# A selective-scan kernel: the broadcast rows of C come to SBUF by DMA from DRAM, issued by ScalarE

## The chip, the core and the metric

The kernel runs on one core of a Trainium2 chip. The metric is the device time of one execution in microseconds; the median of three runs counts. TensorE (PE), VectorE (DVE), ScalarE (ACT), GpSimd (POOL) and SyncE (SP) each work through their own instructions in order and meet only at semaphores, which this kernel sets and waits for by hand.

## What is computed

Nine layers of a vision state-space block run on x of shape (4, 32, 32, 192), then one convolution block at the end. Nearly all of the time goes into the selective scan of a layer, which the reference writes as

```python
def step(h, inp):
    u_t, d_t, B_t, C_t = inp
    h = jnp.exp(d_t[..., None] * A) * h + (d_t * u_t)[..., None] * B_t[:, :, None, :]
    return (h, jnp.einsum('bkdn,bkn->bkd', h, C_t))
```

over L = 1024 positions, for K = 4 directions, 384 channels and N = 16 states. B and C are the same for every channel: one row of 1024 numbers for each direction and state. What concerns us is the last factor: the state h of one n, [384 channels, positions], is multiplied by the row of C of that n and summed over n.

## The kernel before

**Tiling.** A batch entry and a layer are one pass of the outer loops (4 x 9 = 36 passes, called layers below). In a layer the scan has eight *stages* kh: four directions times two halves of 512 positions. A stage has four *bodies* i, a body four states n (called n 0 to n 3 of the body), and each n three channel tiles d of 128 channels. So a body has 12 steps s = 3n + d. Stages with an even kh start a direction: POOL saves the last column of h into `carry` (L962); stages with an odd kh start from it.

**One state n** goes through the engines like this. PE spreads the row of B over 128 partitions by a matmul with a selection matrix into the PSUM bank `BB` (`row_b`, L314). DVE multiplies `du` by it into the buffer `hb[n]` (`times_b`, L750, 1536 columns). ACT makes the decay factors of each step, exp(delta * a), into one of three PSUM banks (L574, waits until the scan three steps before is done). DVE scans, three times 512 columns (L763). POOL multiplies `hb[n]` in place by `crep[n]`, the row of C on all partitions (L966). PE sums the product into `Y0` (L356, identity matmul).

**The row of C before.** PE spreads it with the same kind of matmul as B, into the PSUM bank `CB` (`row_c`, L320); ACT copies it to the SBUF buffer `crep`, one of four slots (`copy_c`, L555), after POOL is done with that slot (`hc_done`). The copy for n + 2 stands behind the third exp of n; for the third n of a body (s == 8) it stands ahead of that exp.

**The unit.** Beside the scan, the engines prepare a quarter of the next stage's `delta` in each body. PE makes raw values in the same bank `CB` (L294), ACT takes the absolute value (L524, after exp 10) and the relu (L527, after exp 11), later an exp and a log (L531, L535, after exps 0 and 1 of the next body). POOL puts it together: three instructions after its product of n 0 (L894, L896, L899), and L905 and three L916 after its product of n 1. The absolute value waits until L905 of the unit before is done (`delta_ready`). The last stage has no unit.

**Order.** All of it is written out by hand, in `scan_body` of each engine. In the first body of a stage ACT stores the sums of the stage before into y after exp 6 (`store_y`, L547), and PE loads y back into `Y0` (L349).

Of the kernel before, what the change touches and what calls it, by code (L numbers as in the profile page):

```python
# [47 lines left out]
LAYER_G = IN_G + OUT_G + UP_G + DOWN_G  # L48
TAIL_G = NH + DT * NH + CT * NH
FREE_A, FREE_B, FREE_H, FREE_C = 3, 1, 4, 4  # L50
TAPS_V = 7
CONV_V = TAPS_V + 1
CONV_P = 1 + 2 * (8 - TAPS_V)
# [19 lines left out]
                            ("sel2", 64), ("sel2b", 4)])  # L73


def build_program(nc, x_in, w_in, w_scan, w_out, w_tail, c_f32, c_bf16, out, depth):
    iters_ln = 3 * depth + 1
    with ExitStack() as ctx:
        def sb(name, shape, dt=F32):
# [2 lines left out]
        def sem(name):  # L82
            return ctx.enter_context(nc.semaphore(name))
# [71 lines left out]
        def stage(kh):  # L155
            k = kh // NH
            j = kh % NH if k < 2 else NH - 1 - kh % NH
            return k, j, k % 2 == 1, k >= 2
# [19 lines left out]
        v_ready, v_abs, v_relu, v_exp, v_w1, v_ln = sem("v_ready"), sem("v_abs"), sem("v_relu"), sem("v_exp"), sem("v_w1"), sem("v_ln")  # L178
        v_step, v_sum, v_delta, v_du = sem("v_step"), sem("v_sum"), sem("v_delta"), sem("v_du")
        hi_ready, r_ready, mid_ready, parts_ready = sem("hi_ready"), sem("r_ready"), sem("mid_ready"), sem("parts_ready")  # L180
        b_ready, c_ready, c_copied = sem("b_ready"), sem("c_ready"), sem("c_copied")
        exp_done, mult_done, scan_done, hc_done, acc_done = sem("exp_done"), sem("mult_done"), sem("scan_done"), sem("hc_done"), sem("acc_done")
        y_evac, carry_saved = sem("y_evac"), sem("carry_saved")
        u_ready, u_abs, u_relu, u_exp, u_w1, u_ln = sem("u_ready"), sem("u_abs"), sem("u_relu"), sem("u_exp"), sem("u_w1"), sem("u_ln")
# [44 lines left out]
        def _(pe):  # L229
# [26 lines left out]
            with pe.Fori(0, B) as b:  # L256
                with pe.Fori(0, depth) as l:
# [48 lines left out]
                                  xd[DTS:DTS + R + 1, 0, 0:HALF], start=True, stop=True).then_inc(v_ready, 1)  # L306
                    pe.wait_ge(hi_ready, (it + 1) * (K * NH))
                    unit(1, 0)
                    pe.wait_ge(u_relu, ONE + it * US + 1)
                    pe.wait_ge(parts_ready, ONE + it * K + K)  # L310

                    def row_b(kh, n, gn):
# [1 line left out]
                        pe.matmul(ps[:, BB, :], sel[:, bass.ds(n, 1), :].rearrange("p a m -> p (a m)"),  # L314
                                  parts[:, stage(kh)[0], stage(kh)[1] * HALF:(stage(kh)[1] + 1) * HALF],
                                  start=True, stop=True).then_inc(b_ready, 1)

                    def row_c(kh, n, gn):
                        pe.wait_ge(c_copied, ONE + gn)
                        pe.matmul(ps[:, CB, :], sel[:, bass.ds(n + N, 1), :].rearrange("p a m -> p (a m)"),  # L320
                                  parts[:, stage(kh)[0], stage(kh)[1] * HALF:(stage(kh)[1] + 1) * HALF],
                                  start=True, stop=True).then_inc(c_ready, 1)

                    def scan_body(kh, i, first, last):
                        k, j, by_columns, _ = stage(kh)
                        gb = it * BODIES_L + kh * BODIES + i
                        gu = it * US + kh * BODIES + i

                        on_kh, on_i = (kh + 2, 0) if last else (kh + 1, i + 1)
                        for m in range(BODY):  # L330
                            gn = gb * BODY + m

                            def ahead(row, far):

                                if last and m + far >= BODY:
                                    if kh + 1 < KH:
                                        row(kh + 1, m + far - BODY)
                                else:
                                    row(kh, i * BODY + m + far)
                            ahead(lambda s, n: row_b(s, n, gn + 3), 3)  # L340
                            if m == 1 and on_kh < KH:
                                pe.wait_ge(u_relu, ONE + gu + 2)
                            ahead(lambda s, n: row_c(s, n, gn + 4), 4)
                            if first and m == 0:

                                pe.wait_ge(y_ready, it * DT + DT)
                                pe.wait_ge(y_evac, ONE + it * (KH * DT) + kh * DT)
                                for d in range(DT):
                                    pe.matmul(ps[:, Y0 + d, :], ident, walk(y[:, d, :], by_columns, j),  # L349
                                              start=True, stop=False)  # L350
                            if m == 0 and on_kh < KH:
                                pe.wait_ge(c_copied, ONE + gn + 5)
                                unit(on_kh, on_i)
                            pe.wait_ge(hc_done, FREE_C + gn + 1)
                            for d in range(DT):
                                mm = pe.matmul(ps[:, Y0 + d, :], ident, hb[:, m, d, :],  # L356
                                               start=False, stop=last and m == BODY - 1)
                            mm.then_inc(acc_done, 1)


                    gn0 = it * BODIES_L * BODY
                    row_c(0, 0, gn0)
                    row_c(0, 1, gn0 + 1)
                    row_b(0, 0, gn0)
                    row_c(0, 2, gn0 + 2)
                    row_b(0, 1, gn0 + 1)
                    row_c(0, 3, gn0 + 3)
                    row_b(0, 2, gn0 + 2)
                    for kh in range(KH):
                        scan_body(kh, 0, True, False)  # L370
# [60 lines left out]
        def _(act):  # L431
            act.sem_inc(y_evac, ONE)
            act.sem_inc(xc_ready, ONE)
            act.sem_inc(u_relu, ONE)
            act.sem_inc(c_copied, ONE)

            def load_exp_and_log():

# [17 lines left out]
            with act.Fori(0, B) as b:  # L456
                with act.Fori(0, depth) as l:
# [35 lines left out]
                    def copy_rows(k):  # L493

                        for j in range(NH):
                            act.wait_ge(xd_summed, it * (K * NH) + k * NH + j + 1)
                            cols = slice(j * HALF, (j + 1) * HALF)
                            nc.scalar.activation(xd[:, k, cols], ps[:, k * NH + j, :], ACT.Identity, bias=one_row)
                            nc.scalar.activation(parts[:, k, cols], ps[:, k * NH + j, :], ACT.Identity, bias=one_row)\
                                .then_inc(hi_ready, 1)  # L500


                    copy_rows(0)
# [44 lines left out]
                                                 ps[:, Y0 + d, :].rearrange("p (a c) -> p a c", a=HR), ACT.Copy)\  # L548
                                .then_inc(y_evac, 1)

                    def copy_c(gn, q):

                        act.wait_ge(c_ready, gn + 1)
                        act.wait_ge(hc_done, gn + 1)
                        nc.scalar.activation(crep[:, q % BODY, :], ps[:, CB, :], ACT.Copy).then_inc(c_copied, 1)  # L555

                    def scan_body(kh, i, first, last):
                        k = stage(kh)[0]
                        gb = it * BODIES_L + kh * BODIES + i
                        gu = it * US + kh * BODIES + i  # L560


                        between = {}
                        if kh + 1 < KH:
                            between |= dict(zip(range(2), unit_steps(gu)[2:]))
                        if kh + 2 < KH or (kh + 2 == KH and not last):
                            between |= dict(zip((10, 11), unit_steps(gu + 1)[:2]))
                        for s in range(STEPS):
                            gs = gb * STEPS + s
                            q = s // DT + 2  # L570
                            if s == 8 and not (last and kh + 1 == KH and q >= BODY):
                                copy_c(gb * BODY + q, q)
                            act.wait_ge(scan_done, gs + 1)
                            nc.scalar.activation(ps[:, A0 + s % FREE_A, :], delta(kh)[:, s % DT, :], ACT.Exp,  # L574
                                                 scale=a_neg[:, bass.ds(k * N * DT + i * STEPS + s, 1)]).then_inc(exp_done, 1)
                            if s in between:
                                between[s]()
                            q = s // DT + 2
                            if s % DT == DT - 1 and s != 8 and not (last and kh + 1 == KH and q >= BODY):
                                copy_c(gb * BODY + q, q)  # L580
                            if s == 6 and first and kh > 0:
                                store_y(kh - 1)

                    act.wait_ge(a_ready, it + 1)
                    copy_c(it * BODIES_L * BODY, 0)
                    copy_c(it * BODIES_L * BODY + 1, 1)
                    for kh in range(KH):
                        if kh == 0:
                            act.wait_ge(v_delta, (it + 1) * DT)
                        else:  # L590
                            act.wait_ge(delta_ready, ONE + it * US + kh * BODIES)
                        scan_body(kh, 0, True, False)

                        with act.Fori(1, BODIES - (kh + 2 >= KH)) as i:
                            scan_body(kh, i, False, False)
                        if kh + 2 >= KH:
                            scan_body(kh, BODIES - 1, False, True)
                    store_y(KH - 1)


# [284 lines left out]
        def _(pool):  # L885
            pool.sem_inc(hc_done, FREE_C)
            pool.sem_inc(delta_ready, ONE)
            with pool.Fori(0, B) as b:
                with pool.Fori(0, depth) as l:
# [58 lines left out]
                    for kh in range(KH):  # L948
                        _, _, _, backwards = stage(kh)
                        with pool.Fori(0, BODIES) as i:  # L950
                            gb = it * BODIES_L + kh * BODIES + i
                            gu = it * US + kh * BODIES + i
                            for nn in range(BODY):
                                gn = gb * BODY + nn
                                pool.wait_ge(scan_done, FREE_A + DT * (gn + 1))
                                pool.wait_ge(c_copied, ONE + gn + 1)
                                if nn == 0 and kh + 1 < KH:
                                    pool.wait_ge(u_exp, gu + 1)
                                if kh % NH == 0:
# [99 lines left out]
```

## Time and profile before

| what | value |
|---|---|
| time, median of 3 runs | 32187.33 us (32176.66 to 32206.47) |
| the profiled execution's own time | 32222.07 us |
| its span in the trace | 32220.3 us |
| busy: DVE, PE, POOL, ACT | 85%, 77%, 73%, 50% of the span |
| mean granted TensorE clock | 0.875 |
| DMA | 174 MB in 32 ms, all of it issued by SP or instruction fetches |

Busy shares are averages over eight stages, a prologue and an epilogue of each layer. To find what sets the time, one takes one body in the steady part of a stage and follows who waits for whom in the timeline until the same instruction comes round again.

### The profile page before, as it was taken

The page shows a single profiled execution, that of the slowest core. Times are in us where ns is not written, and L with a number is a line of the kernel's source. Part 1 is how long each engine was busy: PE and PEld are TensorE (multiplying, and loading weights), DVE is VectorE, ACT ScalarE, POOL GpSimd, SP SyncE. Part 2 cuts the span into 40 slices and gives each one's busy share as a digit, 9 for nine tenths or more (in the row PEclk, how much of TensorE's full clock was granted, in tenths as well). Part 3 has the DMA queues.
Part 4 walks back from the last instruction along what each step waited for, and adds up shares of the span by engine and source line. Part 5 has one row for each costly group of instructions (what it writes and reads, how often), then busy time and mean ns, then how long its engine had stood idle before and what let it go on. Part 6 is the DMA issues. An engine that isn't in the chain of part 4 may idle for free.

```text
span 32220.3 us, 294660 instructions
## 1 busy us (share of the span) xinstructions
PE 24666.6 (77%) x54936; PEld 9880.1 (31%) x54936; DVE 27418.4 (85%) x21599; ACT 15973.4 (50%) x26324; POOL 23483.3 (73%) x14620
## 2 busy tenths in 40 slices
PE   7777777777777777777777777777777777777777
PEld 3333333333333333333333333333333333333333
DVE  9888888888988888888898888888889888888888
ACT  5544444444544444444455444444445544444444
POOL 8777777777877777777687777777778777777777
PEclk8888888888888888888888888888888888888888
DMA  0000000000000000000000000000000000000000
GB/s 9 6 6 6 6 6 6 6 5 1 8 6 6 6 6 6 6 6 5 7 5 4 6 6 6 6 6 6 5 5 7 4 6 6 6 6 6 6 5 2
DMA packets 18536, 174.30 MB, mean 5 GB/s; under 512 B 1952, under 2 KB 2080, under 8 KB 7200
## 3 DMA queue, kind: packets, MB, share of 16 engines
q1 hardware_dynamic: 17312, 160.46, 1.4%
q8 instruction: 466, 7.63, 0.1%
q14 instruction: 758, 6.21, 0.1%
HBM read 157.31 MB, written 3.15 MB: 5 GB/s over the span
## 4 chain that ended last, share of the span: by engine, by line
issue 39%; POOL 27%; PE 15%; DVE 10%; ACT 7%; POOLq 1%; ACTq 1%; DVEq 0%
POOL hb L966 11%; PE ps L356 11%; DVE hb L763 7%; POOL u_w L894 4%; ACT ps L574 4%; DVE hb L750 4%; POOL u_w L896 3%; POOL work L905 3%; POOL hb L931 2%; PE ps L320 2%; PE ps L349 1%; ACT u_r L527 1%; POOL hb L942 1%; POOL work L947 1%; POOL carry L962 1%
## 5 line engine op out<-in xcount | busy, mean ns | idle before, releaser
L966 POOL TENSOR_TENSOR hb<-hb,crep 128x1536 f32<-128x1536 f32 x4608 | 15857.9, 3446 | 1762.3 <-DVE hb L763 1563.8
L356 PE MATMUL ps<-hb,cst 128*128 128x512 f32 x27648 | 14820.0, 679 | 383.6 <-POOL hb L966 360.2
L574 ACT ACTIVATE ps<-work,a_neg 128x512 f32<-128x512 f32 x13824 | 9436.6, 688 | 4031.8 <-DVE hb L763 3934.2
L763 DVE TENSOR_TENSOR_SCAN hb<-ps,hb 128x512 f32<-128x512 f32 x6912 | 7998.0, 1205 | 774.1 <-ACT ps L574 753.0
L763 DVE TENSOR_TENSOR_SCAN hb<-ps,carry,hb 128x512 f32<-128x512 f32 x6912 | 8404.3, 1265 | 255.7 <-ACT ps L574 172.2
L750 DVE TENSOR_TENSOR hb<-work,ps 128x1536 f32<-128x1536 f32 x4608 | 7970.3, 1730 | 374.9 <-PE ps L314 181.1
L356 PEld LDWEIGHTS ps<-hb,cst 128*128 128x128 f32 x27648 | 5846.1, 217 | 6756.2 <-issue 5617.3
L555 ACT ACTIVATE crep<-ps 128x512 f32<-128x512 f32 x4608 | 2720.5, 590 | 3341.6 <-PE ps L320 3184.4
L320 PE MATMUL ps<-parts,sel 128*128 128x512 bf16 x4608 | 1901.0, 413 | 2665.5 <-ACT u_r L527 2370.7
L314 PE MATMUL ps<-parts,sel 128*128 128x512 bf16 x4608 | 1837.3, 399 | 2681.4 <-DVE hb L750 2672.2
L931 POOL TENSOR_TENSOR hb<-xvp,win 128x1024 f32<-128x1024 f32 x216 | 562.0, 2620 | 3992.0 <-ACT xvp L479 3992.0
L524 ACT ACTIVATE u_e<-ps 128x384 f32<-128x384 f32 x1008 | 494.3, 490 | 3952.6 <-POOL work L905 3827.2
L314 PEld LDWEIGHTS ps<-parts,sel 128*128 128x128 bf16 (+1 forms) x4608 | 461.1, 100 | 5281.2 <-issue 2905.6
L294 PE MATMUL ps<-xd,wscan 13*128 (+1 forms) x6048 | 1107.6, 324 | 770.7 <-ACT crep L555 549.9
L320 PEld LDWEIGHTS ps<-parts,sel 128*128 128x128 bf16 (+1 forms) x4608 | 453.8, 98 | 3955.0 <-issue 2480.7
L916 POOL TENSOR_TENSOR work<-work,xc x3024 | 1399.6, 491 | 248.4 <-POOL work L905 248.4
L894 POOL TENSOR_SCALAR u_w<-u_e 128x384 f32<-128x384 f32 x1008 | 1510.1, 1498 | 6.2
L285 PE MATMUL ps<-xc,wscan 128*128 128x512 f32 x1728 | 1186.5, 856 | 287.2 <-ACT xc L490 287.1
L349 PE MATMUL ps<-y,cst 128*128 128x512 f32 x1728 | 1304.0, 903 | 96.3 <-ACT y L547 96.2
L294 PEld LDWEIGHTS ps<-xd,wscan 13*128 13x128 f32 x6048 | 883.7, 216 | 1346.0 <-issue 847.3
L791 DVE SCALAR_TENSOR_TENSOR x<-ps,wout,x 96x512 f32<-96x512 f32 x144 | 107.6, 747 | 1389.6 <-PE ps L253 1389.6
L942 POOL TENSOR_TENSOR hb<-hb 128x512 f32<-128x512 f32 x108 | 211.0, 1954 | 1433.1 <-DVE hb L730 1433.1
(117 smaller groups left out, 18692.7 us busy)
## 6 DMA issues: line engine op xcount, KB each, us to landing
wout<-w_out SPq DMA_DIRECT2D x36, 1641.0 KB, 7.0
wscan<-w_scan SPq DMA_DIRECT2D x36, 1638.0 KB, 6.7
win<-w_in SPq DMA_DIRECT2D x36, 785.0 KB, 4.4
x<-x_in SPq DMA_DIRECT2D x4, 768.0 KB, 5.5
out<-x SPq DMA_DIRECT2D x4, 768.0 KB, 4.3
wscan<-w_tail SPq DMA_DIRECT2D x4, 756.5 KB, 4.2
sel<-c_bf SPq DMA_DIRECT2D x1, 1024.0 KB, 5.6
cst<-c_f SPq DMA_DIRECT2D x1, 192.5 KB, 2.5
```

The source lines that it names most:

```text
L294: mm = pe.matmul(ps[:, CB, d * UC:(d + 1) * UC], dtw[DTS:DTS + R + 1, k * DI + d * 128:k * DI + (d + 1) * 128], xd[DTS:DTS + R + 1, k, bas ...
L314: pe.matmul(ps[:, BB, :], sel[:, bass.ds(n, 1), :].rearrange("p a m -> p (a m)"), parts[:, stage(kh)[0], stage(kh)[1] * HALF:(stage(kh)[1] ...
L320: pe.matmul(ps[:, CB, :], sel[:, bass.ds(n + N, 1), :].rearrange("p a m -> p (a m)"), parts[:, stage(kh)[0], stage(kh)[1] * HALF:(stage(kh ...
L349: pe.matmul(ps[:, Y0 + d, :], ident, walk(y[:, d, :], by_columns, j), start=True, stop=False)
L356: mm = pe.matmul(ps[:, Y0 + d, :], ident, hb[:, m, d, :], start=False, stop=last and m == BODY - 1)
L555: nc.scalar.activation(crep[:, q % BODY, :], ps[:, CB, :], ACT.Copy).then_inc(c_copied, 1)
L574: nc.scalar.activation(ps[:, A0 + s % FREE_A, :], delta(kh)[:, s % DT, :], ACT.Exp, scale=a_neg[:, bass.ds(k * N * DT + i * STEPS + s, 1)] ...
L750: dve.tensor_tensor(hb[:, nn, :, :], du(kh), spread(ps[:, BB, :], DT), ALU.mult)\
L763: dve.tensor_tensor_scan(h, a, h, first, ALU.mult, ALU.add).then_inc(scan_done, 1)
L894: pool.tensor_scalar(u_w[:, :, :], u_e[:, :, :], 1.0, -1.0, ALU.add, ALU.add).then_inc(u_w1, 1)
L916: mult = pool.tensor_tensor(du(kh)[:, d, bass.ds(i * UC, UC)].rearrange("p (a c) -> p a c", a=rows), delta(kh)[:, d, bass.ds(i * UC, UC)]. ...
L966: pool.tensor_tensor(hb[:, nn, :, :], hb[:, nn, :, :], spread_c(crep, nn), ALU.mult)\
```

## The change

A DRAM tensor `c_rows` of [4 directions, 16 states, 1024] is added. After ACT has copied the projections of a direction k to `xd` (`copy_rows`), it waits for its own copies and issues a DMA of the 16 rows of C (partitions 48 to 63 of `xd[:, k]`) to `c_rows[k]`. In the scan ACT no longer copies from PSUM: `copy_c` waits for `hc_done` and issues a DMA of one row of 512 numbers, with a partition step of zero, to all 128 partitions of a `crep` slot. POOL waits on one semaphore for each slot. PE's `row_c` is gone, and with it its waits; PE's unit waits for the relu of the unit before.

`copy_c` also stands elsewhere: behind the first exp of n, not behind its third. It still fetches the row of n + 2.

```diff
@@ PE, scan_body
                             ahead(lambda s, n: row_b(s, n, gn + 3), 3)
-                            if m == 1 and on_kh < KH:
-                                pe.wait_ge(u_relu, ONE + gu + 2)
-                            ahead(lambda s, n: row_c(s, n, gn + 4), 4)
...
                             if m == 0 and on_kh < KH:
-                                pe.wait_ge(c_copied, ONE + gn + 5)
+                                pe.wait_ge(u_relu, ONE + gu + 1)
                                 unit(on_kh, on_i)
@@ ACT, copy_rows
                                 .then_inc(hi_ready, 1)
+                        act.wait_ge(hi_ready, it * (K * NH) + (k + 1) * NH)
+                        act.dma_start(c_rows[k], xd[C_ROW:C_ROW + N, k, :]).then_inc(c_stored, 16)
@@ ACT
-                    def copy_c(gn, q):
-
-                        act.wait_ge(c_ready, gn + 1)
+                    def copy_c(kh, n, gn, q):
+
+                        k, j = stage(kh)[:2]
                         act.wait_ge(hc_done, gn + 1)
-                        nc.scalar.activation(crep[:, q % BODY, :], ps[:, CB, :], ACT.Copy).then_inc(c_copied, 1)
+                        act.dma_start(crep[:, q % BODY, :], c_rows[k, bass.ds(n, 1), j * HALF:(j + 1) * HALF]
+                                      .to_broadcast([128, HALF])).then_inc(c_copied[q % BODY], 16)
@@ ACT, scan_body
                             gs = gb * STEPS + s
-                            q = s // DT + 2
-                            if s == 8 and not (last and kh + 1 == KH and q >= BODY):
-                                copy_c(gb * BODY + q, q)
                             act.wait_ge(scan_done, gs + 1)
                             nc.scalar.activation(ps[:, A0 + s % FREE_A, :], delta(kh)[:, s % DT, :], ACT.Exp,
                                                  scale=a_neg[:, bass.ds(k * N * DT + i * STEPS + s, 1)]).then_inc(exp_done, 1)
                             if s in between:
                                 between[s]()
-                            q = s // DT + 2
-                            if s % DT == DT - 1 and s != 8 and not (last and kh + 1 == KH and q >= BODY):
-                                copy_c(gb * BODY + q, q)
+                            if s % DT == 0:
+                                q = s // DT + FAR_C
+                                if not (last and q >= BODY):
+                                    copy_c(kh, i * BODY + q, gb * BODY + q, q)
+                                elif kh + 1 < KH:
+                                    copy_c(kh + 1, q - BODY, gb * BODY + q, q)
                             if s == 6 and first and kh > 0:
                                 store_y(kh - 1)
...
                     act.wait_ge(a_ready, it + 1)
+                    act.wait_ge(c_stored, 16 * (it + 1) * K)
@@ POOL
-                                pool.wait_ge(c_copied, ONE + gn + 1)
+                                pool.wait_ge(c_copied[nn], 16 * (gb + 1))
```

On ACT, from the first exp of the loop's body to the first row of C, before. L574 is the exp of a step, L531 and L535 are the exp and the log of the unit, L555 is the copy of the row of C:

```order
L574 ACTIVATE ps<-work,a_neg 128x512
L530 ISA
L531 ACTIVATE u_e<-u_e 128x384 [waits u_abs]
L573 REGISTER_ALU
L574 ISA [waits scan_done]
L574 ACTIVATE ps<-work,a_neg 128x512
L535 ACTIVATE u_l<-u_e,one_t 128x384 [waits u_exp]
L573 REGISTER_ALU
L574 ISA [waits scan_done]
L574 ACTIVATE ps<-work,a_neg 128x512
L553 ISA
L555 ACTIVATE crep<-ps 128x512 [waits hc_done,c_ready]
```

And the same place now, up to the second exp (L562 is the exp of a step, L545 the row of C):

```order
L562 ACTIVATE ps<-work,a_neg 128x512
L520 ISA
L521 ACTIVATE u_e<-u_e 128x384 [waits u_abs]
L544 ISA
L545 ISA [waits hc_done]
L545 DMA crep<-c_rows 128x512
L561 REGISTER_ALU
L562 ISA [waits scan_done]
L562 ACTIVATE ps<-work,a_neg 128x512
```

The row of C with its wait for POOL has moved from behind the third exp to ahead of the second.

On PE, at n 1 of the loop's body, before: the row of B (L314), the row of C (L320), the sum of the product (L356):

```order
L314 ISA [waits mult_done]
L314 MATMUL ps<-parts,sel 128x512
L342 ISA
L320 ISA [waits c_copied,u_relu]
L320 MATMUL ps<-parts,sel 128x512
L356 MATMUL ps<-hb,cst 128x512 [waits hc_done]
L356 MATMUL ps<-hb,cst 128x512 x2
```

And now (L316 the row of B, L349 the sum):

```order
L316 ISA [waits mult_done]
L316 MATMUL ps<-parts,sel 128x512
L347 REGISTER_ALU
L349 MATMUL ps<-hb,cst 128x512 [waits hc_done]
L349 MATMUL ps<-hb,cst 128x512 x2
```

The wait for ACT's relu no longer stands ahead of the sum.

## Rows read from the trace of the kernel before

**Rows 1.** Page, part 1: busy us (share of span) xinstructions, by engine.

```profile
PE 24666.6 (77%) x54936; PEld 9880.1 (31%) x54936; DVE 27418.4 (85%) x21599; ACT 15973.4 (50%) x26324; POOL 23483.3 (73%) x14620
```

**Rows 2.** Timeline, POOL, one layer: first products of stages 0 and 7.

```profile
3665.20 3.44 POOL L966 TENSOR_TENSOR hb<-hb,crep 128x1536 f32<-128x1536 f32 x1
...
4275.59 3.44 POOL L966 TENSOR_TENSOR hb<-hb,crep 128x1536 f32<-128x1536 f32 x1 [0.35 <-DVE hb L763]
```

**Rows 3.** Timeline (start, us, instruction, idle before), POOL, body of an even stage.

```profile
4057.91 3.45 POOL L966 TENSOR_TENSOR hb<-hb,crep 128x1536 f32<-128x1536 f32 x1
...
4065.28 3.43 POOL L966 TENSOR_TENSOR hb<-hb,crep 128x1536 f32<-128x1536 f32 x1
4068.67 0.99 POOL L905 TENSOR_TENSOR work<-u_r,u_l 128x384 f32 x1
...
4071.37 3.46 POOL L966 TENSOR_TENSOR hb<-hb,crep 128x1536 f32<-128x1536 f32 x1
...
4079.55 3.44 POOL L966 TENSOR_TENSOR hb<-hb,crep 128x1536 f32<-128x1536 f32 x1
```

**Rows 4.** Timeline, ACT and DVE, the same body and the next one's start.

```profile
4069.76 0.49 ACT L524 ACTIVATE u_e<-ps 128x384 f32<-128x384 f32 x1 [4.46 <-POOL work L905]
4070.15 0.69 ACT L574 ACTIVATE ps<-work,a_neg 128x512 f32<-128x512 f32 x1
4070.87 1.22 DVE L763 TENSOR_TENSOR_SCAN hb<-ps,hb 128x512 f32<-128x512 f32 x1 [1.38 <-ACT ps L574]
...
4073.33 0.68 ACT L574 ACTIVATE ps<-work,a_neg 128x512 f32<-128x512 f32 x1
4073.77 2.34 DVE L763 TENSOR_TENSOR_SCAN hb<-ps,hb 128x512 f32<-128x512 f32 x2
...
4076.02 1.73 DVE L750 TENSOR_TENSOR hb<-work,ps 128x1536 f32<-128x1536 f32 x1
4077.67 3.44 DVE L763 TENSOR_TENSOR_SCAN hb<-ps,hb 128x512 f32<-128x512 f32 x3
```

**Rows 5.** Timeline, PE and DVE, a slower body (stage 2).

```profile
3896.66 0.60 PE L320 MATMUL ps<-parts,sel 128*128 128x512 bf16 x1 [3.10 <-ACT u_r L527]
3897.06 5.32 PE L356 MATMUL ps<-hb,cst 128*128 128x512 f32 x6
...
3902.74 1.75 DVE L750 TENSOR_TENSOR hb<-work,ps 128x1536 f32<-128x1536 f32 x1 [1.36 <-PE ps L314]
```

**Rows 6.** Groups by line: xcount, busy us, mean ns, idle before.

```profile
L555 ACT ACTIVATE crep<-ps 128x512 f32<-128x512 f32 x4608 | 2720.5, 590 | 3341.6 <-PE ps L320 3184.4 <-POOL hb L966 151.6
```

**Rows 7.** Timeline, SP's queue: two DMA issues, one after the other.

```profile
2.98 0.36 SPq L208 DMA_DIRECT2D win<-w_in  x1
3.81 0.33 SPq L214 DMA_DIRECT2D wscan<-w_scan  x1
```

**Rows 8.** Timeline, POOL and DVE, body of an odd stage.

```profile
3774.56 3.44 POOL L966 TENSOR_TENSOR hb<-hb,crep 128x1536 f32<-128x1536 f32 x1 [1.50 <-DVE hb L763]
...
3787.70 6.85 POOL L966 TENSOR_TENSOR hb<-hb,crep 128x1536 f32<-128x1536 f32 x2
...
3790.43 2.46 DVE L763 TENSOR_TENSOR_SCAN hb<-ps,carry,hb 128x512 f32<-128x512 f32 x2
...
3796.05 3.44 POOL L966 TENSOR_TENSOR hb<-hb,crep 128x1536 f32<-128x1536 f32 x1 [1.50 <-DVE hb L763]
```

**Rows 9.** Timeline, ACT and PE, first body of a stage: y.

```profile
4016.04 2.85 ACT L547 ACTIVATE y<-ps 128x512 f32<-128x512 f32 x3 [0.30 <-PE ps L356]
...
4018.94 4.31 PE L349 MATMUL ps<-y,cst 128*128 128x512 f32 x6 [0.51 <-ACT y L547]
```

**Rows 10.** Waits of the whole run, prologue: us in total, times, longest.

```profile
POOL hb L942 <- DVE hb L730: 1433.1, 108, 38.6
```

**Rows 11.** DMA issues: xcount, KB each, median us from issue to landing.

```profile
win<-w_in SPq DMA_DIRECT2D x36, 785.0 KB, 4.4
...
cst<-c_f SPq DMA_DIRECT2D x1, 192.5 KB, 2.5
```

More of the change, by code:

```diff
@@ L50 @@
 FREE_A, FREE_B, FREE_H, FREE_C = 3, 1, 4, 4
+FAR_C = 2
+C_ROW = 32 + N
 TAPS_V = 7
@@ L73, with build_program @@
                             ("sel2", 64), ("sel2b", 4)])
-def build_program(nc, x_in, w_in, w_scan, w_out, w_tail, c_f32, c_bf16, out, depth):
+def build_program(nc, x_in, w_in, w_scan, w_out, w_tail, c_f32, c_bf16, out, c_rows, depth):
     iters_ln = 3 * depth + 1
@@ L180, in build_program @@
         hi_ready, r_ready, mid_ready, parts_ready = sem("hi_ready"), sem("r_ready"), sem("mid_ready"), sem("parts_ready")
-        b_ready, c_ready, c_copied = sem("b_ready"), sem("c_ready"), sem("c_copied")
+        b_ready, c_stored = sem("b_ready"), sem("c_stored")
+        c_copied = [sem(f"c_copied{q}") for q in range(BODY)]
         exp_done, mult_done, scan_done, hc_done, acc_done = sem("exp_done"), sem("mult_done"), sem("scan_done"), sem("hc_done"), sem("acc_done")
@@ L308, in _ @@
                     unit(1, 0)
-                    pe.wait_ge(u_relu, ONE + it * US + 1)
                     pe.wait_ge(parts_ready, ONE + it * K + K)
@@ L316, in row_b @@
                                   start=True, stop=True).then_inc(b_ready, 1)
[L318 to L322, printed above, removed]
                     def scan_body(kh, i, first, last):
@@ L361, in _ @@
                     gn0 = it * BODIES_L * BODY
-                    row_c(0, 0, gn0)
-                    row_c(0, 1, gn0 + 1)
                     row_b(0, 0, gn0)
-                    row_c(0, 2, gn0 + 2)
                     row_b(0, 1, gn0 + 1)
-                    row_c(0, 3, gn0 + 3)
                     row_b(0, 2, gn0 + 2)
@@ L434, in _ @@
             act.sem_inc(u_relu, ONE)
-            act.sem_inc(c_copied, ONE)
             def load_exp_and_log():
@@ L584, in _ @@
                     act.wait_ge(a_ready, it + 1)
-                    copy_c(it * BODIES_L * BODY, 0)
-                    copy_c(it * BODIES_L * BODY + 1, 1)
+                    act.wait_ge(c_stored, 16 * (it + 1) * K)
+                    for q in range(FAR_C):
+                        copy_c(0, q, it * BODIES_L * BODY + q, q)
                     for kh in range(KH):
@@ L592, in _ @@
                         scan_body(kh, 0, True, False)
-                        with act.Fori(1, BODIES - (kh + 2 >= KH)) as i:
+                        with act.Fori(1, BODIES - 1) as i:
                             scan_body(kh, i, False, False)
-                        if kh + 2 >= KH:
-                            scan_body(kh, BODIES - 1, False, True)
+                        scan_body(kh, BODIES - 1, False, True)
                     store_y(KH - 1)
@@ L1055 @@
     out = nc.dram_tensor("out", (B, CP, CT, L), F32, kind="ExternalOutput").ap()
-    build_program(nc, *args, out, depth)
+    c_rows = nc.dram_tensor("c_rows", (K, N, L), F32, kind="Internal").ap()
+    build_program(nc, *args, out, c_rows, depth)
     got = _run(nc, [arrays], core_ids=[0]).results[0]["out"]
```

## The prediction, made before the changed kernel had run

> **What bounds the kernel now.** I read the busy shares first: DVE 85%, POOL 73%, ACT 50% [rows 1]. None is full, so something goes round between them. Then I took one layer in the timeline: from the first product of stage 0 to the first of stage 7 it takes 4275.59 - 3665.20 = 610.4 us for 28 bodies [rows 2], 21.8 us each. That is 610.4 x 36 = 21,974 of 32,222 us, and these 28 bodies are the ones with a unit. Then I followed one body of an even stage from POOL's product of n 0 to the same product of the next body, 79.55 - 57.91 = 21.64 us (times without their thousands) [rows 3]:
>
> - POOL works without a pause: product of n 0, three unit instructions, product of n 1, L905, which ends at 68.67 + 0.99 = 69.66, 11.75 us after the start [rows 3].
> - ACT has waited 4.46 us for that. L524 starts 0.10 us later, exp 11 0.39 after it, and DVE's last scan 0.72 after that, at 70.87, having waited 1.38 [rows 4].
> - DVE goes on: times_b, two scans, times_b, scan. POOL's next product starts 8.68 us after DVE's last scan did [rows 3, 4].
>
> 11.75 + 0.10 + 0.39 + 0.72 + 8.68 = 21.64: the circle closes. It runs POOL, ACT, DVE, POOL, and it contains neither a copy of C nor the matmul that makes it. What the reader should see is the wait in ACT: every exp queued behind L524 waits with it.
>
> PE lengthens some bodies. At n 1 it waits for ACT's relu (3.10 us in one body), only then sums n 1 (5.32 us there), and DVE's times_b waits 1.36 us for the row of B behind it [rows 5]. This is why the mean is 21.8 and not what the two steady bodies give, (16 x 21.64 + 12 x 21.49) / 28 = 21.58 [rows 3, 8].
>
> **The change, part by part.**
>
> *Removed.* 4608 copies of 590 ns on ACT [rows 6] and as many matmuls on PE. ACT is half idle; on the circle these save nothing. The relu's wait on PE goes too: its worth is the lengthening above, 610.4 - (16 x 21.64 + 12 x 21.49) = 6.3 us a layer, if nothing else becomes late.
>
> *Moved.* Here lies the cost. The fetch for the third n (slot 2) stands behind the first exp of a body and waits until POOL is done with slot 2, the product of n 2 of the body before. Behind it on ACT stand the unit's log and exps 1, 2 and 3, so DVE's second scan waits for it. POOL's product of n 2 ends at 71.37 + 3.46 = 74.83, that is 16.92 us after the circle's start [rows 3]. Before, exp 1 started at 73.33 [rows 4], with POOL still in this product. Now, in the even stage:
>
> - ACT sees POOL's end after 0.10 us (the latency by which L524 followed L905) and issues the DMA. No row shows an issue on ACT; on SP one takes 0.33 us, and the spacing of two issues with a wait between them is 0.83 [rows 7]. From below the bound is nothing, if the queue goes on at once. I take 0.33, the issue itself, as nearest. Exp 1 starts at 75.26, the scan 0.72 later [rows 4] at 75.98. A gain is excluded: an issue can't give time back.
> - The two scans took 2.34 [rows 4], so one is 1.17 and the second ends at 77.15. Before it ended at 76.11, and POOL's product started 3.44 us after that [rows 3, 4]. Now it starts at 80.59.
> - The body is 22.68 us, 1.04 more. In the old circle this delay would have been needed at 69.66; the new one, POOL's three products and units in a row, one exp, two scans and a times_b, is simply longer.
>
> In the odd stage the two products of n 2 and n 3 take 6.85 together, so n 2 ends at 87.70 + 3.43 = 91.13; + 0.10 + 0.33 + 0.72 = 92.28; the scan of 1.23 ends at 93.51 against 92.89, and POOL follows 3.16 after it [rows 8]: 96.67. The body is 22.11 against 21.49, 0.62 more.
>
> A layer's 28 bodies are 16 in even and 12 in odd stages: 16 x 22.68 + 12 x 22.11 = 628.2 us against 610.4, which already has the gain on PE in it. 17.8 x 36 = **+641 us**.
>
> The other three fetches of a body have cover. The one at n 2 waits for the product of n 0 (over 3.45 us after the start) and exp 7 is needed later than that; the one at n 3 waits for the product of n 1 and ends at 68.71 + 0.43 = 69.14, so exp 10 reaches DVE at 69.86 and the scans of steps 10 and 11 run to about 72.2, where the last one ended at 72.09 before [rows 3, 4]. This 0.1 us lies in the slack that the longer circle opens. In the last stage POOL has no unit, its products end early, and nothing is late.
>
> *First bodies.* Storing y now stands behind a fetch that waits for the product of n 0: it starts 3.45 + 0.43 = 3.9 us after that product, ends (2.85 long) at 6.7, and PE's loading of y (4.31) at 11.1 [rows 3, 9]. PE then has a unit and a sum (up to 5.32 [rows 5]) ahead of the row of B that DVE needs 72.09 - 57.91 = 14.2 us after the start [rows 3, 4]. In the three even stages after the first this may be late, by nothing up to 2.5 us (11.1 + 5.32 + 0.3 for a row of B, less 14.2). I take 1.0: 3 x 36 x 1.0 = **+108**.
>
> *Added in the prologue.* Four stores of C a layer. The first two lie where ACT idles for PE. The other two stand in the chain to `delta`, at 0.10 + 0.33 each; POOL waits at the end of it, 1433 us in the run [rows 10]. Taken as 1 us a layer, **+36**, between nothing and twice that.
>
> *The transfers.* A fetch is 256 KB. Transfers of 192.5 and 785 KB took 2.5 and 4.4 us to land [rows 11]; the row is needed some 19 us after the issue (from 75 to POOL's product of n 2 at 80.6 + 13.5), so a landing of 3 us is hidden. That 128 reads go to one and the same row of DRAM no row here shows.
>
> *The skill, weighed.* On SP an issue takes 0.33 us where the landing takes 2.5 to 4.4 [rows 7, 11]. The Trainium skill, page "DMA: Bandwidth & Descriptors", section "Issuing engines are not separate DMA queues", holds that the sequencer's time for an issue is usually small against the DMA; by that rule one would leave it out and get 0.33 x 28 x 36 = 333 us less. The rows agree on the ratio, but in this kernel the landing is covered and the issue is not, so I keep it.
>
> The same page, section "Anatomy of one DMA — SWDGE (gpsimd) path", says that a semaphore wait is done by the issuing sequencer before dispatch, and not by the DMA engines. No row here shows a wait of ACT for its own DMA issue; L524 shows that ACT's queue stands behind any wait [rows 4].
>
> **Sum.** 641 + 108 + 36 = +785 us. The profiled execution took 32,222 us, 35 above the median of 32,187; against the median: 32,187 + 785 = **32,970 us**, 2.4% slower.
>
> **Rivals.**
>
> 1. *The moved wait is covered, and PE's relief shows.* If POOL were through with n 2 about 1.1 us earlier in the circle, ACT would pass the fetch without a stop, the old circle would bound every body, and the 6.3 us a layer come as a gain: -227 + 36 gives 32,000 us, faster by 0.6%. Against it: POOL works from n 0 to n 2 without a gap, and its instructions are untouched [rows 3]. For it: only that exp 1 could be served while DVE is still late for another reason.
> 2. *The two cancel.* A part of the wait hidden, about 0.2 us a body left: within 64 us of 32,187.
> 3. *The transfers bound.* Reading one row 128 times might be far slower than distinct rows. It decides from 22.68 / 4 = 5.7 us for each transfer, when they don't overlap. At 8 us a body takes 32: 1152 x (32 - 21.8) = +11,750 us, near 43,900. For it: nothing but the missing row; against it: [rows 11], two transfers of which the larger is three times this one.
>
> **How the numbers follow.** The forecast, with its unknown sizes, gets 0.82; rival 1 0.08, rival 2 0.04, rival 3 0.06. Lower end: issue at nothing (-333), no late first bodies (-108), no prologue (-36): +308, 32,495. Upper end: issue at 0.83 (+504), first bodies at 2.5 (+162), prologue doubled (+36): +1487, 33,674. The range 32,480 to 33,700 holds the forecast's 0.82. Within 0.2% (64 us) is what a measurement here can't tell from no change. Faster 0.08, same 0.04, slower 0.88.
>
> **What would show it.** In the trace after: DVE's idle time moves from the last scan of a body (behind L524) to the second scan of a body, about 1 us, released by the exp behind the fetch. A body takes 22.7 us in even and 22.1 in odd stages; POOL's pause before the product of n 0 grows to match. ACT's longest waits are for POOL's product. The wait of PE for the relu is gone, and with it DVE's waits for the row of B. The issue on ACT's queue shows its own price. The prediction is wrong if exp 1 doesn't follow POOL's product of n 2, if POOL ever waits for a landing of `crep`, or if bodies stay at 21.6.

## The result, and the profile after

The changed kernel takes 33,381.4 us (median of 4 runs, 33,354.9 to 33,401.6), the kernel before 32,182.0 (32,163.9 to 32,206.5): slower by 1199 us, ratio 1.0372 with a 95% interval of 1.0354 to 1.039. The forecast was 32,970, +785. The profiled execution is the shortest of the four: its span is 33,353.1 us, 1132.8 more than that of the kernel before, whose profiled execution took 32,222.07 us, 40 above its median. The working below is between these two executions.

First the page of the changed kernel: span, busy time by engine, then the groups of DVE's times_b and of POOL's product, and the landing of the new transfers. L957 stands where L966 stood, L562 for L574, L754 for L763, L741 for L750, L885 for L894, L545 for the row of C.

```profile
span 33353.1 us, 279073 instructions
...
PE 24188.5 (73%) x50328; PEld 9511.6 (29%) x50328; DVE 27532.9 (83%) x21599; ACT 13600.2 (41%) x21716; POOL 23452.6 (70%) x14620
...
L957 POOL TENSOR_TENSOR hb<-hb,crep 128x1536 f32<-128x1536 f32 x4608 | 15826.1, 3438 | 2328.9 <-DVE hb L754 2130.0
...
L741 DVE TENSOR_TENSOR hb<-work,ps 128x1536 f32<-128x1536 f32 x4608 | 7962.9, 1728 | 253.8 <-POOL work L938 155.1
...
crep<-c_rows ACTq DMA_DIRECT2D x4608, 256.0 KB, 3.2
```

ACT has lost 2373 us of work against [rows 1], as it was meant to, and the program is slower. POOL does the same work in the same time, and DVE takes 115 us more for the same work. Both wait more. The landing takes 3.2 us, and among POOL's waits there is none for it.

The list of waits shows who waits instead. In the kernel before (us in total, times, longest):

```profile
POOL hb L966 <- DVE hb L763: 1563.8, 864, 3.8
...
DVE hb L763 <- ACT ps L574: 925.2, 972, 1.5
...
DVE hb L750 <- PE ps L314: 181.1, 295, 1.5
```

and in the changed kernel:

```profile
ACT ps L562 <- POOL hb L957: 8409.6, 3161, 5.3
...
POOL hb L957 <- DVE hb L754: 2130.0, 864, 4.2
...
DVE hb L754 <- ACT ps L562: 2062.2, 2176, 1.8
...
DVE hb L741 <- PE ps L316: 95.6, 171, 0.7
```

ACT's exps now wait for POOL's product, 8410 us that didn't exist. Most of it is idle time of an engine with time to spare. What reaches DVE is 2062.2 - 925.2 = 1137 us. DVE is also busy for 115 us more, as more of its scans stand alone, and its other waits are 119 us shorter, those for PE's row of B by 86. Together that is the 1133 us by which the span grew.

Where DVE waits has changed too. Before, the whole 925 us lay ahead of the last scan of a body. Now 1131 us lie ahead of scan 10, 669 ahead of scan 1, 214 ahead of scan 7 and 51 ahead of scan 11 (summed over the trace by the step of the scan, counted from 0, so that scan 1 is the second).

A body of an even stage, as in [rows 3, 4], here in stage 0 of the changed kernel (timeline: start, us, instruction, idle before and releaser):

```profile
3834.66 3.44 POOL L957 TENSOR_TENSOR hb<-hb,crep 128x1536 f32<-128x1536 f32 x1
...
3845.69 0.34 ACTq L545 DMA_DIRECT2D crep<-c_rows  x1
...
3846.23 0.69 ACT L562 ACTIVATE ps<-work,a_neg 128x512 f32<-128x512 f32 x1 [5.30 <-POOL hb L957]
...
3846.96 2.34 DVE L754 TENSOR_TENSOR_SCAN hb<-ps,hb 128x512 f32<-128x512 f32 x2 [1.83 <-ACT ps L562]
...
3848.26 3.44 POOL L957 TENSOR_TENSOR hb<-hb,crep 128x1536 f32<-128x1536 f32 x1
...
3850.97 1.22 DVE L754 TENSOR_TENSOR_SCAN hb<-ps,hb 128x512 f32<-128x512 f32 x1
...
3851.73 0.34 ACTq L545 DMA_DIRECT2D crep<-c_rows  x1
...
3852.18 0.69 ACT L562 ACTIVATE ps<-work,a_neg 128x512 f32<-128x512 f32 x1 [2.84 <-POOL hb L957]
...
3852.91 1.22 DVE L754 TENSOR_TENSOR_SCAN hb<-ps,hb 128x512 f32<-128x512 f32 x1 [0.71 <-ACT ps L562]
...
3857.58 3.44 POOL L957 TENSOR_TENSOR hb<-hb,crep 128x1536 f32<-128x1536 f32 x1
```

POOL's product of n 2 ends at 51.70, 17.04 us after the start (times without their thousands). The issue begins 0.03 later, exp 1 0.48 later, the second scan 0.73 after that, having left DVE idle for 0.71; it lasts 1.22, and 3.45 after its end the next body begins. 17.04 + 0.48 + 0.73 + 1.22 + 3.45 = 22.92 us. The two scans that were one piece in [rows 4] now stand apart, and this gap is the one that lies on the circle. The longer one, 1.83 us ahead of scan 10, is not: it stands behind the fetch of slot 1, which waits for the product of n 1, and DVE is through with all that follows from it 0.71 us before exp 1 lets it go on. As an estimate, without the gap of 0.71 the body would be 22.92 - 0.71 = 22.2 us, bound by that other fetch.

The starts of all 4608 products give the length of a body by stage, as a mean over the 36 layers (from the first product of body i to that of body i + 1):

```
                 i = 0   1      2      3       i = 0   1      2      3
stage 0 before   21.69  22.14  22.56  21.97    after  23.18  23.13  22.90  22.79
stage 1          21.49  21.48  21.48  21.58           22.69  22.58  22.34  22.46
stage 2          21.65  21.97  21.99  22.09           23.28  23.22  22.96  22.85
stage 3          22.20  21.48  21.48  21.58           23.69  22.47  22.21  22.34
stage 4          21.65  21.97  21.99  21.90           23.63  23.03  22.78  22.66
stage 5          21.50  21.49  21.49  21.59           22.71  22.67  22.42  22.53
stage 6          21.67  22.17  22.65  21.11           23.29  23.22  22.97  23.05
stage 7          21.03  20.99  20.99   -              22.47  20.99  20.99   -
```

The 28 bodies of stages 0 to 6 took 610.0 us and take 640.0: 30.0 x 36 = 1081 us of the 1133. The first body of stage 7 adds 1.44 x 36 = 52. The rest of a layer is as long as it was.

### The profile page after: what moved, and what is told of

It reads as the page before. It is cut to its first block, busy times and chain, and to the rows that moved or that the text cites. A ratio compares the mean times of both kernels' runs of the same rounds, so it can differ in the third digit from the quotient of the medians.

```text
span 33353.1 us, 279073 instructions
## 1 busy us (share of the span) xinstructions
PE 24188.5 (73%) x50328; PEld 9511.6 (29%) x50328; DVE 27532.9 (83%) x21599; ACT 13600.2 (41%) x21716; POOL 23452.6 (70%) x14620
## 4 chain that ended last, share of the span: by engine, by line
issue 42%; POOL 36%; DVE 10%; ACT 4%; PE 3%; POOLq 2%; ACTq 2%; DVEq 0%
POOL hb L957 20%; DVE hb L754 6%; POOL u_w L885 4%; DVE hb L741 4%; POOL u_w L887 3%; POOL work L896 3%; ACT ps L562 3%; POOL hb L922 2%; POOL work L907 2%; PE ps L342 1%; PE ps L349 1%; ACTq L545 1%; POOLq L907 1%; ACT u_l L525 1%; POOL carry L953 1%
## 5 line engine op out<-in xcount | busy, mean ns | idle before, releaser
L957 POOL TENSOR_TENSOR hb<-hb,crep 128x1536 f32<-128x1536 f32 x4608 | 15826.1, 3438 | 2328.9 <-DVE hb L754 2130.0
L349 PE MATMUL ps<-hb,cst 128*128 128x512 f32 x27648 | 15156.9, 692 | 1164.6 <-POOL hb L957 1154.9
L562 ACT ACTIVATE ps<-work,a_neg 128x512 f32<-128x512 f32 x13824 | 9354.1, 687 | 14282.2 <-POOL hb L957 8409.6
L754 DVE TENSOR_TENSOR_SCAN hb<-ps,hb 128x512 f32<-128x512 f32 x6912 | 8067.9, 1207 | 1409.1 <-ACT ps L562 1388.3
L754 DVE TENSOR_TENSOR_SCAN hb<-ps,carry,hb 128x512 f32<-128x512 f32 x6912 | 8465.2, 1267 | 760.1 <-ACT ps L562 673.9
L741 DVE TENSOR_TENSOR hb<-work,ps 128x1536 f32<-128x1536 f32 x4608 | 7962.9, 1728 | 253.8 <-POOL work L938 155.1
L349 PEld LDWEIGHTS ps<-hb,cst 128*128 128x128 f32 x27648 | 5739.3, 218 | 7940.2 <-issue 5814.1
L316 PE MATMUL ps<-parts,sel 128*128 128x512 bf16 x4608 | 1927.9, 418 | 6270.1 <-DVE hb L741 6004.2
L316 PEld LDWEIGHTS ps<-parts,sel 128*128 128x128 bf16 (+1 forms) x4608 | 461.0, 100 | 9642.8 <-issue 5520.6
L342 PE MATMUL ps<-y,cst 128*128 128x512 f32 x1728 | 1498.2, 1026 | 534.6 <-ACT y L537 534.6
L885 POOL TENSOR_SCALAR u_w<-u_e 128x384 f32<-128x384 f32 x1008 | 1507.0, 1495 | 6.5
L953 POOL COPY carry<-hb 128x3 f32 x2304 | 431.8, 187 | 1458.9 <-DVE hb L754 1458.9
L694 DVE SCALAR_TENSOR_TENSOR y<-xvp,win,y 128x1024 f32<-128x1024 f32 x648 | 1192.2, 1840 | 23.1
L890 POOL TENSOR_TENSOR u_r<-u_r,u_w 128x384 f32<-128x384 f32 x1008 | 1005.9, 998 | 161.0 <-POOL u_w L887 161.0
L887 POOL TENSOR_TENSOR u_w<-u_w,u_e 128x384 f32<-128x384 f32 x1008 | 1004.7, 997 | 84.1
```

Of the source, the lines that this page charges most:

```text
L349: mm = pe.matmul(ps[:, Y0 + d, :], ident, hb[:, m, d, :], start=False, stop=last and m == BODY - 1)
L741: dve.tensor_tensor(hb[:, nn, :, :], du(kh), spread(ps[:, BB, :], DT), ALU.mult)\
L754: dve.tensor_tensor_scan(h, a, h, first, ALU.mult, ALU.add).then_inc(scan_done, 1)
L885: pool.tensor_scalar(u_w[:, :, :], u_e[:, :, :], 1.0, -1.0, ALU.add, ALU.add).then_inc(u_w1, 1)
L887: pool.tensor_tensor(u_w[:, :, :], u_w[:, :, :], u_e[:, :, :], ALU.subtract).then_inc(u_lost, 1)
L957: pool.tensor_tensor(hb[:, nn, :, :], hb[:, nn, :, :], spread_c(crep, nn), ALU.mult)\
```

## The experiments

Theory A: the fetch's wait for POOL, moved ahead of exp 1, makes a longer circle, and this carries the loss. Rival B: the DMA costs it, by its traffic (B1) or by ACT's time for the issue (B2). The kernel before took 32,155 to 32,170 us beside these runs. TensorE's mean granted clock, 0.875 before and 0.864 now, is no third rival: run 8 is the slowest of all, at 0.882 to 0.884.

**1. The fetches back in the copies' places.**

```diff
                         for s in range(STEPS):
                             gs = gb * STEPS + s
+                            if s == 8:
+                                fetch(4)
                             act.wait_ge(scan_done, gs + 1)
...
-                            if s % DT == 0:
-                                q = s // DT + FAR_C
...
+                            if s % DT == DT - 1 and s != 8:
+                                fetch(s // DT + FAR_C)
```

`fetch(q)` calls `copy_c` for slot q just as the removed lines do.

> The changed kernel, but the fetches of C stand where the copies stood before (behind the third exp of each n; for the third n ahead of it). Theory A, the wait moved to ahead of exp 1 costs the time: the bodies fall back to the circle through L905, 21.6 us in even and 21.5 in odd stages, without the lengthening by PE; 36 layers x (640 - 604 + 1.4) us less than the changed kernel: 32,035 us (31,950 to 32,200), no slower than the kernel before. Rival B, the DMA itself costs it (4608 issues on ACT, 1.2 GB of traffic): 33,200 to 33,400, as the changed kernel.

32,046.2 us (32,031.4 to 32,050.3), ratio to before 0.9962 (0.9948 to 0.9976). The whole loss is gone, with all 4608 issues still on ACT and all the traffic still there. That speaks against B1, and against B2 as a price that an issue has wherever it stands. The 28 bodies take 605.2 us, and none but the first of stage 3 is above 21.8. The program is even 0.4% faster than before, by PE's relief: the idle time ahead of DVE's times_b is 204 us in its trace and 375 in that of the kernel before.

**2. Only the fetch of slot 2 back.**

```diff
-                            if s % DT == 0:
-                                q = s // DT + FAR_C
...
+                            if s in (2, 3, 6, 9):
+                                fetch(s // DT + FAR_C)
```

> The changed kernel, with only the fetch of slot 2 moved back to behind exp 2; those at exps 3, 6 and 9 stay. Theory A: the circle through POOL's product of n 2 is gone, and the next one comes to light, through the product of n 1 and the fetch behind exp 9: exp 10 reaches DVE at 10.8 + 0.5 to 0.75 + 0.72 us, 0.2 to 0.5 us a body over the circle through L905. 615 us for 28 bodies and late first bodies: 32,550 us (32,400 to 32,700). Rival B, the DMA itself: 33,200 to 33,400. A third reading, that each of the four fetches costs alike: about 33,080.

32,516.3 us (32,514.4 to 32,520.8), ratio 1.0109 (1.0092 to 1.0125). One fetch of four gives back 33,363 - 32,516 = 847 of the 1317 us between the changed kernel (33,363 in run 5) and run 1. The rest is what comes to light behind it, the wait for the product of n 1 ahead of exp 10 and the late first bodies: bodies of 22.1 and 22.0 us in the loop, 21.8 in straight code. In its trace DVE waits 1141 us ahead of scan 10 and no longer ahead of scan 1. So the longest wait of the changed kernel cost nothing there as long as the circle through slot 2 was the longer one.

**3. SP issues the fetches.**

```diff
@@ SP, layer loop, after the load of wout
+                    sp.wait_ge(c_stored, 16 * (it + 1) * K)
...
+                    for kh in range(KH):
+                        with sp.Fori(0, BODIES) as i:
+                            fetch_body(kh, i)
@@ fetch_body: for each of the four slots
+                        sp.wait_ge(hc_done, gn + 1)
+                        sp.dma_start(crep[:, q % BODY, :], c_rows[k, bass.ds(n, 1), j * HALF:(j + 1) * HALF]
+                                     .to_broadcast([128, HALF])).then_inc(c_copied[q % BODY], 16)
@@ ACT
-                                    copy_c(kh, i * BODY + q, gb * BODY + q, q)
...
```

> The changed kernel, with the same 4608 fetches, waits for POOL included, issued by SP in a loop of its own; ACT neither waits for POOL's products nor issues them. Theory A: the old circle without PE's lengthening, 32,035 us (31,950 to 32,150). Rival B1, the traffic of the fetches slows the engines: above 33,000. Rival B2, the price is ACT's time for the issue: also about 32,035, so this run tells A from B1 alone.

32,045.7 us (32,035.8 to 32,058.2), ratio 0.9964 (0.9949 to 0.9978), the time of run 1. The traffic costs nothing that these runs can tell.

**4. SP issues, ACT still waits.** As run 3, and `copy_c` on ACT is the wait alone:

```diff
                     def copy_c(kh, n, gn, q):
...
                         act.wait_ge(hc_done, gn + 1)
-                        act.dma_start(crep[:, q % BODY, :], ...
```

> SP issues the fetches as in the run sp_issue, but ACT still waits for POOL's products at the places of the changed kernel (behind exps 0, 3, 6 and 9), without issuing anything. Theory A: the wait carries most of the loss and the issue the rest. From POOL's end to exp 1 there would be 0.1 to 0.2 us in place of 0.48 (straight code) and 0.75 (loop), 13 us a layer less: 32,910 us (32,800 to 33,050). Rival B2, the issue is what costs: 32,000 to 32,200.

32,879.9 us (32,878.7 to 32,886.4), ratio 1.0221 (1.0204 to 1.0238). The wait alone, without an issue on ACT, costs 32,880 - 32,046 = 834 us over run 3; the issue adds 33,363 - 32,880 = 484. So the issue is far from free where it stands behind that wait; in run 1 ACT issues as often and pays nothing. From the timeline, in the loop:

```profile
4107.41 3.45 POOL L967 TENSOR_TENSOR hb<-hb,crep 128x1536 f32<-128x1536 f32 x1
...
4111.07 0.69 ACT L575 ACTIVATE ps<-work,a_neg 128x512 f32<-128x512 f32 x1 [1.61 <-POOL hb L967]
```

Exp 1 follows the product's end (10.86) by 0.21 us, at the upper end of what was expected.

**5. The changed kernel again,** beside runs 6 and 7.

> The changed kernel unchanged, on the chip of the three runs beside it, as the number to compare them with: 33,380 us (33,330 to 33,430).

33,363.5 us (33,358.2 to 33,412.1), ratio 1.0372 (1.0358 to 1.0386).

**6. ACT's middle loop written out.** Two fetches in the trace of the changed kernel, both in stage 1 and both behind exp 0: in the loop's body,

```profile
3893.51 6.85 POOL L957 TENSOR_TENSOR hb<-hb,crep 128x1536 f32<-128x1536 f32 x2
...
3897.15 0.35 ACTq L545 DMA_DIRECT2D crep<-c_rows  x1
...
3897.72 0.69 ACT L562 ACTIVATE ps<-work,a_neg 128x512 f32<-128x512 f32 x1 [2.55 <-POOL hb L957]
```

and in the last body, which is straight code:

```profile
3938.88 6.84 POOL L957 TENSOR_TENSOR hb<-hb,crep 128x1536 f32<-128x1536 f32 x2
...
3942.36 0.34 ACTq L545 DMA_DIRECT2D crep<-c_rows  x1
...
3942.81 0.69 ACT L562 ACTIVATE ps<-work,a_neg 128x512 f32<-128x512 f32 x1 [2.70 <-POOL hb L957]
```

Half of the pair is the product of n 2. It ends at 96.94 and 42.30; exp 1 follows after 0.78 in the loop and 0.51 in straight code. The issue itself is as long in both.

```diff
-                        with act.Fori(1, BODIES - 1) as i:
+                        for i in range(1, BODIES - 1):
                             scan_body(kh, i, False, False)
```

> The changed kernel, with ACT's loop over the two middle bodies written out. The forecast took 0.43 us from POOL's end to exp 1; the trace shows 0.48 in straight code and 0.75 in the loop. Theory: the 0.27 us more belong to the loop (the wait and the address stand as instructions of their own), and 14 of 28 bodies have them on the circle: 14 x 0.27 x 36 = 136 us less, 33,245 us (33,150 to 33,300). Rival: the 0.27 is covered by something else, or the longer code costs as much: 33,330 to 33,430.

33,273.9 us (33,249.8 to 33,293.1), ratio 1.0346 (1.0332 to 1.036): 90 us less than run 5, the two ranges apart. The mechanism holds; two thirds of its expected worth came. Most bodies that were in the loop are now as long as those that weren't (stage 4: 22.78 and 22.78), while two others are 0.2 to 0.3 longer than their like (stage 2 i = 0, 23.17; stage 3 i = 2, 22.50); why, wasn't tried.

**7. The store of y ahead of the fetch.**

```diff
+                            if s == 6 and first and kh > 0:
+                                store_y(kh - 1)
                             if s % DT == 0:
                                 q = s // DT + FAR_C
...
-                            if s == 6 and first and kh > 0:
-                                store_y(kh - 1)
```

> The changed kernel, with the store of y put ahead of the fetch behind exp 6, not behind it. Theory: the first bodies of the stages 3, 4 and 7, which store a stage that walks by columns, lose 1.2, 0.6 and 1.45 us since the store waits for POOL's product of n 0; the time comes back, 3.25 x 36 = 117 us less: 33,265 us (33,200 to 33,320). Rival: the long stores themselves are what is late there: 33,330 to 33,430.

33,257.4 us (33,246.3 to 33,274.7), ratio 1.0339 (1.0325 to 1.0353): 106 us less than run 5. The first bodies of stages 3, 4 and 7 fall from 23.69, 23.63 and 22.47 to 22.56, 23.07 and 20.98 us; they were late through the store's place.

**8. The kernel before, with its copy for slot 2 behind exp 0.** No DMA of C in it:

```diff
+                            if s == 0:
+                                copy_c(gb * BODY + 2, 2)
                             q = s // DT + 2
-                            if s % DT == DT - 1 and s != 8 and not (last and kh + 1 == KH and q >= BODY):
+                            if s % DT == DT - 1 and s not in (2, 8) and not (last and kh + 1 == KH and q >= BODY):
```

> The kernel before, no DMA in it, with one change: ACT's copy of the row of C of slot 2 stands behind the first exp of a body and not behind the third. Theory A, the place of the wait alone costs the time: POOL's product of n 2 (17.0 us), 0.1 to 0.2 us, a copy of 0.5 to 0.6, exp, two scans, times_b: 23.0 us in even and 22.5 in odd stages, 33,350 us (33,100 to 33,600). Rival B, the DMA costs it: 32,190 (32,100 to 32,300).

33,959.1 us (33,924.7 to 33,976.4), ratio 1.0554 (1.0538 to 1.057). It speaks for A and against B, since the place alone makes a kernel without DMA slow, but it lies 359 us above its range. One body of its timeline tells why (start, us, instruction, idle before; L555 is the copy, L968 the product, L765 the scan):

```profile
4083.41 0.53 PE L320 MATMUL ps<-parts,sel 128*128 128x512 bf16 x1 [4.71 <-ACT u_r L527]
...
4083.58 3.44 POOL L968 TENSOR_TENSOR hb<-hb,crep 128x1536 f32<-128x1536 f32 x1
...
4083.73 4.34 PE L356 MATMUL ps<-hb,cst 128*128 128x512 f32 x6
...
4088.12 0.38 PE L320 MATMUL ps<-parts,sel 128*128 128x512 bf16 x1
...
4088.54 0.60 ACT L555 ACTIVATE crep<-ps 128x512 f32<-128x512 f32 x1 [2.95 <-PE ps L320]
...
4089.75 1.22 DVE L765 TENSOR_TENSOR_SCAN hb<-ps,hb 128x512 f32<-128x512 f32 x1 [2.74 <-ACT ps L574]
```

POOL's product of n 2 ends at 87.02, but the copy starts at 88.54: it waits for PE's row of C, which stands behind the relu's wait and a sum of 4.34 us. Where PE is quick the bodies are as expected (stage 4, i = 0 to 2: 22.90, 22.87, 22.88; stage 5, i = 0: 22.51), elsewhere up to 24.9. So a copy in that place waits for the later of two engines, and the DMA spares it one of them.

**9. A test of the old circle, and a faster version.** Run 3 with the unit's absolute value behind exp 11:

```diff
-                            between |= dict(zip((10, 11), unit_steps(gu + 1)[:2]))
+                            absolute, positive = unit_steps(gu + 1)[:2]
+                            between[11] = lambda: (absolute(), positive())
```

> The run sp_issue with one more move: ACT takes the absolute value of the unit, which waits for POOL's L905, behind exp 11 and not ahead of it. Theory A says that the circle POOL, L905, absolute value, exp 11, DVE bounds the kernel before and the run sp_issue; without it DVE and POOL bound a body at about 21.0 us in place of 21.6: 28 x 0.6 x 36 = 600 us less than sp_issue, 31,450 us (31,250 to 31,750). Rival: the circle is a way of reading the trace and DVE's wait comes back elsewhere in the body: 31,950 to 32,100.

31,464.9 us (31,457.6 to 31,474.8), ratio 0.9784 (0.9767 to 0.98), 581 us less than run 3. In its groups DVE's scans have hardly a wait for ACT left:

```profile
L756 DVE TENSOR_TENSOR_SCAN hb<-ps,carry,hb 128x512 f32<-128x512 f32 x6912 | 8354.6, 1262 | 83.5 <-ACT ps L573 11.0 <-DVE hb L743 11.0
...
L756 DVE TENSOR_TENSOR_SCAN hb<-ps,hb 128x512 f32<-128x512 f32 x6912 | 7936.0, 1201 | 56.1 <-ACT ps L573 37.1
```

The 28 bodies take 589.7 us, 21.06 each. The circle through L905 was what bound run 3, and the kernel before, which has the same circle.

## Why the prediction was right or wrong, point by point

- **What bounds the kernel before**: right. Run 9 removes one link of the circle and 581 us go.
- **The moved wait as the cost**: right in cause and sign. Exp 1 follows POOL's product of n 2, DVE idles ahead of its second scan, and the body is the sum that the prediction wrote out. Runs 1, 2 and 4 show it; run 3 excludes the traffic.
- **"The other three fetches of a body have cover"**: only in part. The fetch of slot 1, the one at n 3 behind exp 9, makes a body of 21.8 to 22.1 us by itself (run 2), 0.2 to 0.5 above the old circle, where the prediction had 0.1. Only the longer circle through slot 2 covers it. So DVE's idle time did not all move to its second scan, as forecast: 669 us lie there, about 0.6 us a body, and 1131 ahead of scan 10.
- **The size, +641 us for the bodies**: too small; this is the term that failed. A layer's 28 bodies grew by 30.0 us, of which 1.8 are late first bodies (stage 3 by 1.2, stage 4 by 0.6 over the body that follows), so 28.2 where the prediction had 17.8. The 10.4 us missing are, by the rows (0.4 of them only because the prediction's layer took 610.4 us and the mean over all layers is 610.0):
  - The step "latency 0.10 and issue 0.33" was 0.48 in straight code and 0.75 in the loop, and 14 of the 28 circles go through the loop: 14 x 0.32 + 14 x 0.05 = 5.2 us. The issue as such was right (0.34 against 0.33). What was missed is the price of register work around it, which run 6 shows.
  - In odd stages the scan starts 0.84 and not 0.72 us after its exp does; the 0.72 was read in an even stage. 12 x 0.12 = 1.4.
  - The chosen body's product of n 2 ended 16.92 after the start. In the even stages' mean over all layers it is 17.02, before and after alike: 16 x 0.10 = 1.6. One body is a sample: stage 4, from which it was taken, has 16.9, the other even stages 17.0 to 17.1.
  - A scan by itself takes 0.05 more (1.22 and 1.28) than half of a pair: 28 x 0.05 = 1.4. Together 9.6 of the 10.4.
- **Late first bodies, +108 us**: the sum came out (106 in run 7), but by luck. I put 1.0 us each in stages 2, 4 and 6; it is 1.2, 0.6 and 1.4 us in 3, 4 and 7. The store does start 3.9 us after the product. But the 2.85 us of [rows 9] belong to the store of a stage that walks by columns, and only those three first bodies have one; the other stores take 1.6 us and make nothing late.
- **"The last stage is not touched"**: it is, in its first body, by 1.44 us: the same store.
- **Prologue, +36 us**: not shown. From the last product of a layer to the first of the next it takes 7214 us in total in both traces, but 7248 in that of run 5, which is the same kernel; a term of 36 us can't be told in that. That a store's issue stands in the chain there was an assumption.
- **Transfers hidden**: right. 3.2 us to land, where 3 were taken for hidden, and no wait for it.
- **PE's relief**: right in kind, smaller in size. It is in run 1, 124 us faster than before, where rival 1 had forecast 191 for a kernel without the moved wait. DVE's waits for the row of B, said to go, went from 181 to 96 us.
- **The weighing of the issue**: right to keep it. The Trainium skill, page "DMA: Bandwidth & Descriptors", section "Issuing engines are not separate DMA queues", has the sequencer's time for an issue as usually small against the DMA. It is here (0.34 against 3.2 us), and yet run 4 puts 484 us on it, because it stands on the path and the landing doesn't. The same page of the Trainium skill, section "Anatomy of one DMA — SWDGE (gpsimd) path", has the issuing sequencer do the wait. The trace of the changed kernel agrees, with 8410 us of exps on ACT that wait for POOL's product behind it.

## What to carry to other kernels

When a copy becomes a DMA issued by the same engine, its data movement leaves the engine, but its wait stays in the engine's queue: look at what stands behind that wait, not at what the copy cost. An engine at 50% can hold the whole kernel if it waits at the wrong place; SP did the same waits for nothing in run 3. The longest idle time need not be the costly one: follow the circle that closes. And when pricing a new circle, take each link from the stage and the code form (loop or straight) where it will stand.

## What was not expected of the hardware

- A DMA issue on ACT takes 0.34 us, as on SP, but in a loop 0.75 us pass from the end of POOL's product to the next exp against 0.48 in straight code. The 0.27 lie in the register and wait instructions on either side: in the loop a FUSED_REGOPS (60 ns, the median) and a MOVE (29 ns) stand ahead of each issue, 2304 times, and in straight code neither does.
- 128 reads of one and the same 2 KB of DRAM land in 3.2 us, 256 KB, between what [rows 11] show for 192.5 and 785 KB of distinct rows. 1.2 GB of it left DVE's times_b at 1728 ns (1730 before) and POOL's product at 3438 (3.44 to 3.46 us in [rows 3]).
